# Split operands for the keys and values of a two-layer network's first stage

## The chip, the cores and the metric

One core of a Trainium2 chip runs one program. Its engines work from queues of their own and meet at semaphores: TensorE (PE, its weight loads PEld), VectorE (DVE), ScalarE (ACT), GpSimd (POOL) and SyncE (SP, which here only issues DMAs). The metric is the device time of one execution in microseconds.

## The reference, cut to what matters

Two layers over 4096 tokens of 256 features. Each layer normalises x and adds an attention and a mixture of experts to it. In layer 0 the attention has no softmax, so that keys and values are reduced to K^T V of each head, and each token goes to two of eight experts:

```
xn = layernorm(x)
k = rope(xn @ Wk + bk);  v = xn @ Wv + bv;  q = rope(xn @ Wq + bq)      # 16 heads of 16
attn = (q @ k.T / 4) @ v @ Wo + bo
top2 of xn @ router_w.T;  h = relu(xn @ w1[e])**2;  y = h @ w2[e]       # 8 experts, width 512
x1 = x + attn + sum of the two y by softmax weight
```

rope turns feature pair n of a head by the angle position x 10000^-n, n = 0 to 7. In float32 the sine is 0 from n = 5 on for the positions in use, or too small to count, and the cosine differs from 1 only for n = 0 by what the new kernel keeps. Layer 1 has block attention with softmax, and experts that choose their tokens.

## The kernel before

**Order of the work.** All instructions are written out by hand for each engine in one block; each engine runs its own in order. The stage of this change takes the tokens in 16 pairs of tiles of 128. For pair m, VectorE takes moments (pair_stats, pair_scale, L1593 to L1607), ScalarE normalises (normal, L1243), TensorE transposes into bank 0 (transpose_pair, L722), ScalarE copies the transposed x to SBUF (copy_xT_pair, L1248), TensorE adds biases (L738 and L739, one_s of 64 rows times a bias of 64 rows), values with the router's 8 columns (values, L747, 264 columns) and keys (keys, L754, 256 columns). Each float32 product stands in the trace as two records. ScalarE copies values and logits out of their banks. VectorE rotates the keys straight out of their bank (rotate and rotate_add: L1620 cosine product, L1628 two sine products, L1633 sum), finds the two best experts (top, choose), and with TensorE's running counts (rank) gives each token a slot in the buffer of its expert (place, L1670 and L1674). TensorE adds K^T V two pairs later (key_value, L767). The loops of all engines run over m from 0 to 16, with each step one or more pairs behind the one before it.

**The scatter.** GpSimd writes the normalised rows to the buffer rows_by_expert in DRAM. One half of a pair (scatter_x, L2213 and L2216) is an iota, which writes the row's return address behind the row, and two indirect DMAs, one of each tile. Half k = 1 goes out with the same rows and another address, so it waits until half k = 0 has landed. The order is (0, k0), (1, k0), (0, k1), (2, k0), (1, k1) and so on. Each half waits for its slots. normal for pair m waits, from m = 8 on, for both scatters of pair m - 8, whose rows it overwrites.

**Behind the stage.** VectorE makes the table of row tiles (L1720 to L1748), then rotates the last pair and splits weights. TensorE projects queries in eight groups (project, L801), and between the seventh and the eighth of them transposes the first gathered rows (transpose_rows(0), L865). ScalarE copies each projection out (copy_q, L1271). The experts' products (hidden_pair, L882) come behind the eighth projection's copies. SyncE waits for the tables, then for all scatters (L570), loads the third and fourth q tables, each behind one of GpSimd's query rotations (rotate_q, L2233 to L2237, behind all of its scatters), and then the first row tiles (load_rows, L535 and L537).

**Split weights.** The experts' products use split operands: hi is the value in the format fp32r, lo the rest, and a product is hi hi + lo hi + hi lo, in three passes. W2 is split in the same way, high half on ScalarE (high_w2_0, L1264), low half on VectorE (low_w2_0, L1690): five experts' high and three experts' low halves at pairs 11 to 16, the others behind the stage.

**Loads.** SyncE loads x for pair m + 4 behind the normalisation of pair m, and with each pair from 4 on one weight of 0.5 MB: W2 of the eight experts, then W1. The last five W1 loads go out together, and the constants of layer 1 (1.2 MB) behind them.

Of the kernel before, what the change touches and what calls it, by code (L numbers as in the profile page):

```python
# [29 lines left out]
P = 128  # L30
# [9 lines left out]
JR = HD0 // 2  # L40
NH1, DK = 8, 32
# [45 lines left out]
def two_layers(nc, x, wqkv0, bq0, bkv0, wo0, bo0, rw0, w1_0, w2_0,  # L87
# [11 lines left out]
    with ctx:  # L99
# [48 lines left out]
        v_all = r2[:, :].rearrange("p (h t n) -> p h t n", h=2, t=NT)  # L148
        pid0 = sb("pid0", [P, 1])
# [132 lines left out]
        XP, NX = 4, 8  # L282
        a_xn = work([NX, 2, D + 1], reset=True)
# [6 lines left out]
        kprod, krot, st_ps = sem("k_products"), sem("k_rotated"), sem("ktv_in_psum")  # L290
# [125 lines left out]
        s_ps, mx_r, sub_r, p_r, rc_r = (sem("att_in_psum"), sem("row_max"), sem("shifted"), sem("exp_ready"),  # L416
# [5 lines left out]
        part_r, cnt_ps, cnt_used = sem("counts_ready"), sem("counts_in_psum"), sem("counts_used")  # L422
# [48 lines left out]
        def _(sp):  # L471
# [11 lines left out]
            sp.dma_start(wqkv0_s[:, :, 0:2 * D], wqkv0_v[:, :, D:3 * D]).then_inc(consts, 16)  # L483
            sp.dma_start(wqkv0_s[:, :, 2 * D:KVR], rw0.rearrange("(c p) n -> p c n", p=P)).then_inc(consts, 16)
# [227 lines left out]
        def _(pe):  # L712
# [15 lines left out]

            def biases(m):
# [9 lines left out]
                pe.matmul(bank[1 + m % 2][:, :], one_s[0:64, :], over_mid(bias0_s[0:64, 0:D], 2), start=True, stop=False)  # L739

            def values(m):
                if m == 0:
                    pe.wait_ge(consts, 16 * 2)
                pe.wait_ge(aT_sb, 2 * (m + 1))
                for j in range(2):
                    for c in range(DC):
                        last = pe.matmul(bank[4 + j][:, 0:D + E], xT_of(m, j, c), wqkv0_s[:, c, D:KVR],  # L747
                                         start=False, stop=c == DC - 1)
                last.then_inc(v_ps, 1)

            def keys(m):
                for j in range(2):
                    for c in range(DC):
                        last = pe.matmul(bank[1 + m % 2][:, j * D:(j + 1) * D], xT_of(m, j, c), wqkv0_s[:, c, 0:D],  # L754
                                         start=False, stop=j == 1 and c == DC - 1)
# [60 lines left out]
            def weigh_values(b):  # L816
                pe.wait_ge(kvm_r, b + 1)
                if b == 0:
                    pe.wait_ge(kprod, 3 * NPR)
# [406 lines left out]
        def _(act):  # L1226
# [18 lines left out]

            def copy_xT_pair(m):
# [14 lines left out]
            def high_w2_0(e):  # L1261
                if e == 0:
                    act.wait_ge(w2_in, 16 * E)
                act.activation(w2_hi[:, e, :], r1[:, e, DC * H:2 * DC * H], ACT.Copy).then_inc(w2hi_r, 1)  # L1264
# [37 lines left out]
            act.activation(bias0_s[0:64, :], bias_raw[0:64, :], ACT.Copy).then_inc(bias_r, 1)  # L1302
            normal(0)
            for m in range(NPR + 1):
                if m < NPR:
# [16 lines left out]
            for g in range(1, NQ):  # L1322
# [4 lines left out]
                if g <= 2:  # L1327
                    high_w2_0(E - 3 + g)
# [243 lines left out]
        def _(dve):  # L1572
# [37 lines left out]
            def rotate(m):  # L1610
                dve.wait_ge(k_ps, m + 1)
                if m == 0:
                    dve.wait_ge(w1_in, 16 * 2)
                if m >= 2:
                    dve.wait_ge(st_ps, m - 1)
                if m >= 1:
                    dve.wait_ge(krot, m)
                tb = 2 * m % BT
                kp = bank[1 + m % 2]
                dve.tensor_tensor(a_kr[:, m % 2, :].rearrange("p (j h n) -> p j h n", j=2, n=JR),  # L1620
                                  kp[:, :].rearrange("p (j h n) -> p j h n", j=2, n=JR),
                                  cosk_s[:, tb * JR:(tb + 2) * JR].rearrange("p (j n) -> p j n", j=2).unsqueeze(2)
                                  .broadcast_to([P, 2, 2 * NH0, JR]), ALU.mult).then_inc(kprod, 1)
                k5 = kp[:, :].rearrange("p (j r h n) -> p j r h n", j=2, r=2, n=JR)
                t5 = a_t.rearrange("p (j r h n) -> p j r h n", j=2, r=2, n=JR)
                s4 = sink_s[:, tb * 2 * JR:(tb + 2) * 2 * JR].rearrange("p (j r n) -> p j r n", j=2, r=2)
                for r in range(2):
                    dve.tensor_tensor(t5[:, :, r], k5[:, :, 1 - r],  # L1628
                                      s4[:, :, r, :].unsqueeze(2).broadcast_to([P, 2, NH0, JR]), ALU.mult).then_inc(kprod, 1)

            def rotate_add(m):
                dve.wait_ge(kprod, 3 * (m + 1))
                dve.tensor_tensor(a_kr[:, m % 2, :], a_kr[:, m % 2, :], a_t, ALU.add).then_inc(krot, 1)  # L1633
# [65 lines left out]
            pair_scale(1)  # L1699
# [710 lines left out]
```

## Time and profile before

| | |
|---|---|
| three runs, us | 760.25, 760.42, 761.84 (median 760.42) |
| profiled execution, span | 761.9 us |
| busy: PE, DVE, ACT, POOL | 716.6, 564.2, 438.9, 456.4 us |
| chain of waits by engine | PE 84%, DVE 7%, no wait that the profile shows 3%, ACT 2%, DMA 1%, POOL 1% |
| DMA queues' share of 16 engines | hardware 41.0%, GpSimd's 13.3% |
| granted TensorE clock, mean | 0.988 |

The profiled execution is a single one; its span is its first to its last instruction, and no other time of it is given. The ends of matmuls are modelled, so that records of one engine can overlap; the distance from one start to the next is the better measure there.

### The profile page before, as it was taken

Reading aid. Unit: us, or ns where it says so; the run is one execution under the profiler, and the core shown is the slowest. Engines: PE = TensorE matmul, PEld = TensorE weight load, DVE = VectorE, ACT = ScalarE, POOL = GpSimd, SP = SyncE. Lnnn points to the kernel's source line nnn. Section 1 sums busy time; section 2 is a strip of 40 time slices with the busy share of each in tenths; the row PEclk is TensorE's granted clock in tenths of the full one; section 3 lists DMA queues with packets and bytes.
Section 4 is the critical chain, followed back from the end, with each engine's and each line's share of the span. In section 5 each row is a group of like instructions: output and inputs, shape, how many; then the busy total and the mean of one; then the engine's idle time right before and its main releaser. Section 6 shows DMA issues by size and latency. Waiting matters only on the chain.

```text
span 761.9 us, 19272 instructions
## 1 busy us (share of the span) xinstructions
PE 716.6 (94%) x6112; PEld 631.8 (83%) x6112; DVE 564.2 (74%) x1280; ACT 438.9 (58%) x928; POOL 456.4 (60%) x577
## 2 busy tenths in 40 slices
PE   6999999799999999999998999899999899999994
PEld 4888864699999999999977999777778678888883
DVE  4888874788778887788758886589998766676632
ACT  5444525576776776755526888456677664544411
POOL 3676777889798696988422323024376645665363
PEclk9999999999999999999999999799999999999997
DMA  9799752343454344453168996145457755666342
GB/s 255 209 266 277 210 148 75 90 134 108 132 151 123 112 125 138 124 136 107 48 184 274 300 288 184 29 95 123 107 110 194 222 194 133 147 148 147 54 56 28
DMA packets 151103, 113.96 MB, mean 150 GB/s; under 512 B 59359, under 2 KB 141282, under 8 KB 151012
## 3 DMA queue, kind: packets, MB, share of 16 engines
q1 hardware_dynamic: 137812, 86.94, 41.0%
q0 software_dynamic: 12624, 25.35, 13.3%
q8 instruction: 49, 0.80, 0.4%
q10 hardware_dynamic: 576, 0.53, 0.3%
q14 instruction: 42, 0.34, 0.1%
HBM read 68.68 MB, written 40.80 MB: 144 GB/s over the span
## 4 chain that ended last, share of the span: by engine, by line
PE 84%; DVE 7%; issue 3%; ACT 2%; DMA 1%; POOL 1%; SPq 0%; POOLq 0%; DVEq 0%; ACTq 0%
PE banks L917 13%; PE bank L1173 11%; PE bank L882 11%; PE banks L1184 5%; PE bank L973 5%; PE banks L747 4%; PE banks L812 4%; PE bank L893 4%; PE bank L754 3%; PE bank L1080 3%; PE bank L1063 3%; PE banks L990 3%; PE bank L865 2%; PE bank L1052 2%; PE banks L801 2%
## 5 line engine op out<-in xcount | busy, mean ns | idle before, releaser
L917 PE MATMUL banks<-r_split,rt_split 128*128 x852 | 111.0, 285 | 1.1 <-issue 0.9
L917 PEld LDWEIGHTS banks<-r_split,rt_split 128*128 128x128 f32 x852 | 105.1, 191 | 1.9 <-issue 1.9
L2247 POOL DMA_INDIRECT ults_by_choice_and_token<-rw,y_id x71 | 79.1, 1114 | 45.1 <-ACT rw L1361 34.6
L1173 PE MATMUL bank<-r_split 128*128 128x512 f32 x384 | 89.6, 391 | 1.3 <-issue 1.1
L882 PE MATMUL bank<-wqkv_split,rt_split 128*128 128x256 f32 x560 | 86.9, 286 | 4.2 <-DVE rt_split L1767 4.1
L1173 PEld LDWEIGHTS bank<-r_split 128*128 128x128 f32 x384 | 71.4, 188 | 16.3 <-issue 1.9
L2346 POOL DMA_INDIRECT out_x<-r,idx x32 | 50.2, 1568 | 52.9 <-DVE r L2105 45.2
L882 PEld LDWEIGHTS bank<-wqkv_split,rt_split 128*128 128x128 f32 x560 | 76.0, 189 | 5.9 <-DVE rt_split L1767 5.4
L2216 POOL DMA_INDIRECT rows_by_expert<-rw,slots x64 | 68.0, 1062 | 18.6 <-issue 9.8
L1767 DVE TENSOR_TENSOR rt_split<-r,rt_split 128x512 fp32r<-128x512 f32 x56 | 62.1, 1149 | 18.7 <-ACT rt_split L1290 16.6
L1792 DVE TENSOR_TENSOR rt_split<-rw,rt_split 128x512 fp32r<-128x512 f32 x71 | 63.1, 919 | 6.3 <-ACT rt_split L1354 6.0
L2274 POOL TENSOR_TENSOR rw<-rw,bo_s 128x512 f32<-128x512 f32 x16 | 20.7, 1291 | 58.8 <-DVE rw L1841 54.5
L1539 ACT ACTIVATE r<-bank 128x512 f32<-128x512 f32 x32 | 19.2, 599 | 63.7 <-PE bank L1173 63.7
L1786 DVE TENSOR_TENSOR rw<-rw 128x512 f32<-128x512 f32 x44 | 41.5, 944 | 19.0 <-ACT rw L1343 18.6
L1343 ACT ACTIVATE rw<-bank 128x512 f32<-128x512 f32 x71 | 41.9, 590 | 19.6 <-PE bank L882 11.5
L1354 ACT ACTIVATE rt_split<-rw 128x512 fp32r<-128x512 f32 x71 | 41.3, 618 | 17.9 <-DVE rw L1786 17.9
L1184 PE MATMUL banks<-r_split 128*128 128x256 f32 x384 | 48.4, 285 | 1.5 <-DVE r_split L2095 0.8
L973 PE MATMUL bank<-rt_split,wqkv_split 128*128 128x256 f32 x384 | 49.3, 283 | 0.3 <-ACT r L1418 0.3
L1184 PEld LDWEIGHTS banks<-r_split 128*128 128x128 f32 x384 | 46.7, 192 | 2.4 <-DVE r_split L2095 1.2
L973 PEld LDWEIGHTS bank<-rt_split,wqkv_split 128*128 128x128 f32 x384 | 46.3, 188 | 1.0 <-issue 0.7
L1290 ACT ACTIVATE rt_split<-r 128x512 fp32r x56 | 32.3, 624 | 24.8 <-PE bank L882 24.7
L2304 POOL DMA_INDIRECT r<-rows_layer,idx x32 | 35.8, 1118 | 16.8 <-issue 16.5
(275 smaller groups left out, 1759.3 us busy)
## 6 DMA issues: line engine op xcount, KB each, us to landing
rt<-in_w SPq DMA_DIRECT2D x24, 512.0 KB, 4.8
rw<-rows_by_expert SPq DMA_DIRECT2D x71, 128.0 KB
r<-in_w SPq DMA_DIRECT2D x16, 512.0 KB, 7.4
rt<-ults_by_choice_and_token SPq DMA_DIRECT2D x32, 256.0 KB, 4.1
rw<-in_x SPq DMA_DIRECT2D x16, 256.0 KB, 4.8
rw<-in_sin_q SPq DMA_DIRECT2D x32, 128.0 KB
rw<-x_layer SPq DMA_DIRECT2D x16, 256.0 KB
x_plus_bias<-rw SPq DMA_DIRECT2D x16, 256.0 KB, 3.5
```

What stands on the lines that cost most here:

```text
L882: last = pe.matmul(bank[1 + b][:, k * 2 * P:(k + 1) * 2 * P], w[:, c, o:o + P], x[d % 2][:, c, :], start=n == 0, stop=n == 3 * DC - 1)
L917: last = pe.matmul(bank[6 + t % 2][:, 0:D], hidden_T(h, t, c), w[:, ds(e2, 1), o + c * D:o + (c + 1) * D], start=n == 0, stop=n == 3 * HC - 1)
L973: last = pe.matmul(bank[banks[b]][:, j % 2 * D:(j % 2 + 1) * D], w[:, c, j * P:(j + 1) * P], x[:, v.k % 2, c, :], start=k == 0, stop=k == ...
L1173: last = pe.matmul(bank[2 * (hb % 2) + k][:, :], w[:, o:o + P], x[:, s.par, c, :], start=n == 0, stop=n == 3 * DC - 1)
L1184: last = pe.matmul(bank[6 + i % 2][:, 0:D], h[:, s.par, c, i * P:(i + 1) * P], w[s.par][:, o:o + D], start=c == 0 and n == 0, stop=c == HC ...
L1343: act.activation(c_r[:, t % 2, :], bank[1 + t % 2][:, :], ACT.Relu).then_inc(relu_sb, 1)
L1767: dve.tensor_tensor(c_w1lo[:, c, :].unsqueeze(1), r1[:, ds(e1, 1), c * H:(c + 1) * H], c_w1hi[:, c, :].unsqueeze(1).bitcast(F32), ALU.subt ...
L1786: dve.tensor_tensor(c_sq[:, t % 2, :], c_r[:, t % 2, :], c_r[:, t % 2, :], ALU.mult).then_inc(sq_r, 1)
L1792: dve.tensor_tensor(c_lo[:, t % XB, :, :].rearrange("p c n -> p (c n)"), c_sq[:, t % 2, :], c_hi[:, t % XB, :, :].rearrange("p c n -> p (c ...
L2216: pool.indirect_dma_start(xs0_d[:, :], bass.IndirectOffsetOnAxis(slots0_v[:, k, GT * g + j:GT * g + j + 1], 0), a_xn[:, g % NX, j, :], Non ...
L2247: pool.indirect_dma_start(y0_d[:, :], bass.IndirectOffsetOnAxis(y_id[:, t:t + 1].bitcast(I32), 0), c_y[:, t % XB, :], None, bounds_check=l ...
L2346: pool.indirect_dma_start(out[:, :], bass.IndirectOffsetOnAxis(idx1[:, e * TE + i:e * TE + i + 1], 0), f_y[s.par][:, i, :], None, bounds_c ...
```

## The change

From pair 2 on (NF = 2) keys and values are made of split operands. ScalarE writes the high half of the transposed x (high_xT_pair), VectorE the low half out of the same bank (low_xT_pair), and the next transposes wait for it. The weights of keys, values and router are loaded to another place (wkv_raw) and split once, by ScalarE behind copy_values(0) and by VectorE ahead of rotate(0). Three products over 128 features take the place of one float32 product. Keys are copied out of their bank by ScalarE (copy_keys), and VectorE rotates the copy: sine products over 5 of 8 feature pairs (JS), a cosine product over one (JC), and a sum over 5. place(m) still stands behind rotate(m). The biases use all 128 rows, with rows of zeros. W2's halves are all split behind the stage, two of ScalarE's behind each of the query copies 1 to 4. SyncE loads W2 with two pairs of three, all W1 together behind the last pair, and layer 1's constants once the last keys are made, since the split weights lie in their place. In layer 1 two waits of VectorE use its common semaphore in place of semaphores of their own.

```diff
+JS, JC = 5, 1
+        wkv_raw = r2[:, 0:DC * KVR].rearrange("p (c n) -> p c n", c=DC)
+        wkv_hi, wkv_lo = wq1_lo[:, :, 0:KVR], wq1_hi[:, :, 0:KVR]
...
+        NF = 2
...
             for m in range(XP, NPR):
                 load_pair(m)
                 e = m - XP
-                if e < E:
-                    load_w2_0(e)
-                else:
-                    load_w1_0(e - E)
+                if e % 3 != 2:
+                    load_w2_0(e - e // 3)
...
-            for e in range(NPR - XP - E, E):
+            for e in range(E):
                 load_w1_0(e)
+            sp.wait_ge(k_ps, NPR)
...
+                if m > NF:
+                    pe.wait_ge(axlo_r, m - NF)
...
+            def products(m, j):
+                if m < NF:
+                    return [(xT_of(m, j, c), wkv_raw[:, c, :], c == DC - 1) for c in range(DC)]
+                hi, lo = (v[:, m % 2, :, j * P:(j + 1) * P] for v in (a_xhi, a_xlo))
+                return [(x[:, c, :], w[:, c, :], c == DC - 1 and w is wkv_lo)
+                        for c in range(DC) for x, w in ((hi, wkv_hi), (lo, wkv_hi), (hi, wkv_lo))]
...
-                    pe.wait_ge(kprod, 3 * (m - 1))
+                    pe.wait_ge(k_sb, m - 1)
                 for j in range(2):
-                    pe.matmul(bank[4 + j][:, 0:D + E], one_s[0:64, :], bias0_s[0:64, D:KVR], start=True, stop=False)
+                    pe.matmul(bank[4 + j][:, 0:D + E], one_s, bias0_s[:, D:KVR], start=True, stop=False)
...
             for m in range(NPR + 1):
+                if NF <= m < NPR:
+                    high_xT_pair(m)
+                if m >= 2:
+                    copy_keys(m - 2)
                 if m < NPR:
                     copy_xT_pair(m)
...
+                if m == 1:
+                    act.activation(wkv_hi, wkv_raw, ACT.Copy).then_inc(wkv_r, 1)
                 if m + 2 < NPR:
                     root(m + 2)
-                if m >= 11:
-                    high_w2_0(m - 11)
+            copy_keys(NPR - 1)
             copy_q(0)
...
-                if g <= 2:
-                    high_w2_0(E - 3 + g)
+                if g <= 4:
+                    high_w2_0(2 * g - 2)
+                    high_w2_0(2 * g - 1)
...
             def rotate(m):
-                dve.wait_ge(k_ps, m + 1)
+                dve.wait_ge(k_sb, m + 1)
...
                 for r in range(2):
+                    mark(dve.tensor_tensor(k_t[:, :, r], k5[:, :, 1 - r, :, 0:JS],
+                                           s4[:, :, r, 0:JS].unsqueeze(2).broadcast_to([P, 2, NH0, JS]), ALU.mult))
+                marked()
+                k4 = a_kr[:, m % 2, :].rearrange("p (j h n) -> p j h n", j=2, n=JR)[:, :, :, 0:JC]
+                mark(dve.tensor_tensor(k4, k4, cosk_s[:, tb * JR:(tb + 2) * JR].rearrange("p (j n) -> p j n", j=2)
+                                       [:, :, 0:JC].unsqueeze(2).broadcast_to([P, 2, 2 * NH0, JC]), ALU.mult))
...
+                if m == 2:
+                    dve.wait_ge(wkv_r, 1)
+                    dve.tensor_tensor(wkv_lo, wkv_raw, wkv_hi.bitcast(F32), ALU.subtract).then_inc(wkv_r, 1)
                 if m >= 2:
                     rotate(m - 2)
                     place(m - 2)
+                if NF <= m < NPR:
+                    low_xT_pair(m)
...
-                if 13 <= m < NPR:
-                    low_w2_0(m - 13)
...
-            for e in range(3, E):
+            for e in range(E):
                 low_w2_0(e)
```

## Rows read from the trace of the kernel before

**Rows 1.** Chain that ended last: start us, us, what.
```profile
125.94 5.15 PE banks L801 x12
131.09 0.68 issue
...
151.27 0.60 issue
```

**Rows 2.** Timeline of SyncE's DMA issues: start us, us, queue, line, out<-in, count.
```profile
64.09 3.10 SPq L494 DMA_DIRECT2D r<-in_w  x5
...
122.73 0.34 SPq L543 DMA_DIRECT2D rw<-in_cos_q  x1
...
127.69 0.36 SPq L535 DMA_DIRECT2D rw<-rows_by_expert  x1
```

**Rows 3.** Timeline of GpSimd: [idle before it, and what ended that].
```profile
24.59 0.13 POOL L2213 IOTA rw<- 128x2 int32 x1 [1.95 <-DVE slots L1674]
...
30.64 0.99 POOL L2216 DMA_INDIRECT rows_by_expert<-rw,slots  x1 [0.28 <-POOL rw L2213]
31.94 1.34 POOL L2216 DMA_INDIRECT rows_by_expert<-rw,slots  x1 [0.30 <-issue]
...
116.09 0.13 POOL L2213 IOTA rw<- 128x2 int32 x1 [2.49 <-DMA rows_by_expert<-rw,slots]
...
117.88 1.95 POOL L2216 DMA_INDIRECT rows_by_expert<-rw,slots  x1 [0.30 <-issue]
...
120.40 1.42 POOL L2234 TENSOR_TENSOR rw<-r,rw 128x128 f32<-128x128 f32 x1
```

**Rows 4.** Waits, first 190 us: us in total, times, longest us.
```profile
POOL rw L2213 <- DMA rows_by_expert<-rw,slots: 6.6, 5, 2.9
```

**Rows 5.** The page's groups: busy us, mean ns of one, idle before.
```profile
L2216 POOL DMA_INDIRECT rows_by_expert<-rw,slots x64 | 68.0, 1062 | 18.6 <-issue 9.8
```

**Rows 6.** Timeline of TensorE over one pair of tiles.
```profile
50.43 0.51 PE L738 MATMUL banks<-rt_split 64*128 64x264 f32 x2
50.78 0.39 PE L739 MATMUL bank<-rt_split 64*128 64x512 f32 x1
51.10 2.05 PE L747 MATMUL banks<-wqkv,r 128*128 128x264 f32 x8
52.98 1.89 PE L754 MATMUL bank<-wqkv,r 128*128 128x256 f32 x8
54.71 0.38 PE L767 MATMUL bank<-rt 128*128 128x128 f32 x2
...
56.21 0.51 PE L738 MATMUL banks<-rt_split 64*128 64x264 f32 x2
```

**Rows 7.** Timeline of TensorE in layer 1: split products of 264 columns.
```profile
477.35 3.07 PE L990 MATMUL banks<-wqkv_split,rt_split 128*128 128x264 f32 x24
```

**Rows 8.** Windows, one pair: length, busy PE, PEld, DVE, ACT, POOL (count); clock, DMA.
```profile
26.80:32.60 5.80, 5.80 (x38) 5.04 (x37) 4.65 (x24) 2.43 (x6) 4.61 (x7) 1.00 0.61 195
```

**Rows 9.** Groups of VectorE by shape, first 190 us.
```profile
L1628 DVE TENSOR_TENSOR rt<-bank,rt 128x256 f32<-128x256 f32 x32 | 11.9, 413 | 0.0
L1633 DVE TENSOR_TENSOR rt<-rt 128x512 f32<-128x512 f32 x16 | 10.9, 684 | 0.0
...
L1772 DVE TENSOR_TENSOR wqkv_split<-bank,wqkv_split 128x512 fp32r<-128x512 f32 x4 | 2.8, 691 | 5.0 <-ACT wqkv_split L1278 4.9
```

**Rows 10.** Timeline of VectorE behind the stage: low halves of W2.
```profile
115.49 6.02 DVE L1690 TENSOR_TENSOR r_split<-r,r_split 128x1024 fp32r<-128x1024 f32 x5
```

**Rows 11.** Windows of 2 us in layer 1, columns as in rows 8.
```profile
488.00:490.00 2.00, 1.23 (x16) 1.12 (x15) 1.53 (x6) 0.77 (x2) 0.00 (x0) 0.50 0.65 98
```

**Rows 12.** Chain that ended last, at the program's start.
```profile
6.93 1.08 PE bank L722 x4
...
9.18 3.82 PE banks L747 x8
...
17.37 1.98 PE banks L747 x8
```

More of the change, by code:

```diff
@@ L148, in two_layers @@
         v_all = r2[:, :].rearrange("p (h t n) -> p h t n", h=2, t=NT)
+        wkv_raw = r2[:, 0:DC * KVR].rearrange("p (c n) -> p c n", c=DC)
+        wkv_hi, wkv_lo = wq1_lo[:, :, 0:KVR], wq1_hi[:, :, 0:KVR]
+        a_xhi, a_xlo = (r2s[:, o:o + 4 * 2 * P].rearrange("p (b c n) -> p b c n", b=2, c=DC)
+                        for o in (NT * D - 16 * P, NT * D - 8 * P))
         pid0 = sb("pid0", [P, 1])
@@ L735, in biases @@
                 if m >= 2:
-                    pe.wait_ge(kprod, 3 * (m - 1))
+                    pe.wait_ge(k_sb, m - 1)
                 for j in range(2):
-                    pe.matmul(bank[4 + j][:, 0:D + E], one_s[0:64, :], bias0_s[0:64, D:KVR], start=True, stop=False)
-                pe.matmul(bank[1 + m % 2][:, :], one_s[0:64, :], over_mid(bias0_s[0:64, 0:D], 2), start=True, stop=False)
+                    pe.matmul(bank[4 + j][:, 0:D + E], one_s, bias0_s[:, D:KVR], start=True, stop=False)
+                pe.matmul(bank[1 + m % 2][:, :], one_s, over_mid(bias0_s[:, 0:D], 2), start=True, stop=False)
             def values(m):
@@ L743, in values @@
                     pe.wait_ge(consts, 16 * 2)
-                pe.wait_ge(aT_sb, 2 * (m + 1))
+                if m < NF:
+                    pe.wait_ge(aT_sb, 2 * (m + 1))
+                else:
+                    pe.wait_ge(axlo_r, m - NF + 1)
+                if m == NF:
+                    pe.wait_ge(wkv_r, 2)
                 for j in range(2):
-                    for c in range(DC):
-                        last = pe.matmul(bank[4 + j][:, 0:D + E], xT_of(m, j, c), wqkv0_s[:, c, D:KVR],
-                                         start=False, stop=c == DC - 1)
+                    for x, w, end in products(m, j):
+                        last = pe.matmul(bank[4 + j][:, 0:D + E], x, w[:, D:KVR], start=False, stop=end)
                 last.then_inc(v_ps, 1)
@@ L752, in keys @@
                 for j in range(2):
-                    for c in range(DC):
-                        last = pe.matmul(bank[1 + m % 2][:, j * D:(j + 1) * D], xT_of(m, j, c), wqkv0_s[:, c, 0:D],
-                                         start=False, stop=j == 1 and c == DC - 1)
+                    for x, w, end in products(m, j):
+                        last = pe.matmul(bank[1 + m % 2][:, j * D:(j + 1) * D], x, w[:, 0:D],
+                                         start=False, stop=j == 1 and end)
                 last.then_inc(k_ps, 1)
@@ L1244, in normal, with high_xT_pair, copy_keys @@
                                    bias=a_nm[:, m % 2, j:j + 1], scale=a_rs[:, m % 2, j:j + 1]).then_inc(xn_r, 1)
+            def high_xT_pair(m):
+                act.wait_ge(aT_ps, 2 * (m + 1))
+                if m >= 2:
+                    act.wait_ge(k_ps, m - 1)
+                act.activation(a_xhi[:, m % 2, :, :], bank[0][:, :].rearrange("p (c n) -> p c n", c=DC), ACT.Copy)\
+                   .then_inc(axhi_r, 1)
+            def copy_keys(m):
+                act.wait_ge(k_ps, m + 1)
+                if m >= 2:
+                    act.wait_ge(st_ps, m - 1)
+                act.activation(a_kr[:, m % 2, :], bank[1 + m % 2][:, :], ACT.Copy).then_inc(k_sb, 1)
             def copy_xT_pair(m):
@@ L1618, in rotate @@
                 tb = 2 * m % BT
[L1619 to L1624, printed above, removed]
@@ new lines, in rotate, with low_xT_pair @@
+                mark(dve.tensor_tensor(k4, k4, cosk_s[:, tb * JR:(tb + 2) * JR].rearrange("p (j n) -> p j n", j=2)
+                                       [:, :, 0:JC].unsqueeze(2).broadcast_to([P, 2, 2 * NH0, JC]), ALU.mult))
+            def rotate_add(m):
+                marked()
+                k4 = a_kr[:, m % 2, :].rearrange("p (j h n) -> p j h n", j=2, n=JR)[:, :, :, 0:JS]
+                dve.tensor_tensor(k4, k4, k_t.rearrange("p j r h n -> p j (r h) n"), ALU.add).then_inc(krot, 1)
+            def low_xT_pair(m):
+                dve.wait_ge(axhi_r, m - NF + 1)
+                dve.wait_ge(aT_sb, 2 * (m + 1))
+                if m >= 2:
+                    dve.wait_ge(k_ps, m - 1)
+                dve.tensor_tensor(a_xlo[:, m % 2, :, :], bank[0][:, :].rearrange("p (c n) -> p c n", c=DC),
+                                  a_xhi[:, m % 2, :, :].bitcast(F32), ALU.subtract).then_inc(axlo_r, 1)
@@ L1699, in _ @@
             pair_scale(1)
+            k_t = a_t[:, 0:4 * NH0 * JS].rearrange("p (j r h n) -> p j r h n", j=2, r=2, n=JS)
             dve.wait_ge(made, 3)
@@ L1903, in judge @@
                 dve.wait_ge(cnt_ps, r + 1)
-                dve.tensor_scalar(missed[:, :], bank[3][:, D:D + 1], CAP - 0.5, bit_f[:, ds(r, 1)],
-                                  ALU.is_lt, ALU.mult).then_inc(cnt_used, 1)
-                dve.wait_ge(cnt_used, r + 1)
+                link(dve.tensor_scalar(missed[:, :], bank[3][:, D:D + 1], CAP - 0.5, bit_f[:, ds(r, 1)],
+                                       ALU.is_lt, ALU.mult))
                 dve.scalar_tensor_tensor(thr[:, :], thr[:, :], bit_i[:, ds(r + 1, 1)], missed[:, :],
```

31 lines of the change are left out of this document (14 added, 17 removed).

## The prediction

> **What bounds the kernel now.** The page's busy shares come first: TensorE holds 94% of the span and the chain of waits runs over it for 84%, so one would read the whole kernel as TensorE-bound, the first stage too. The chain where that stage's work ends says more: TensorE finishes its query projections at 131.09, waits 0.68, and only then transposes the first gathered rows [rows 1]. That wait has nothing to do with TensorE. SyncE loads those rows from the buffer that GpSimd fills, and SyncE's queue shows when: it gets to the third q table at 122.73 and to the first row tile at 127.69 [rows 2]. Before that it stood in two waits, for all scatters and for GpSimd's first query rotation, which is queued on GpSimd behind the last scatter. GpSimd's own timeline is therefore the third view [rows 3]: the second scatter half starts at 24.59, and from there it runs with hardly a gap to the last issue, 117.88 + 1.95 = 119.83. That is 31 halves in 95.24 us. An undisturbed half is an iota 0.15, a gap 0.28, an issue 0.99, a gap 0.30 and an issue 0.98: 2.70, 84 us in all. The other 11 us are waits for the landing of an earlier scatter, 6.6 us in five places with 2.9 the longest [rows 4], and stretched issues, the 1.34 at 31.94 and the 1.95 at 117.88 among them: the 64 take 68.0 us, 5.3 more than 64 x 0.98 [rows 5].
>
> So two chains run beside each other in the first 131 us, TensorE's and GpSimd's. They reach the row transposes 0.68 us apart, GpSimd's last. A faster TensorE alone moves nothing.
>
> **TensorE's part of the change.** One pair of tiles takes 56.21 - 50.43 = 5.78 us; values are 52.98 - 51.10 = 1.88 of it, keys 54.71 - 52.98 = 1.73 [rows 6]. From pair 2 on these 16 records (8 products in two passes each) become 24 split products. 24 of that kind, with 264 columns, took 3.07 with a tail of about 0.28 on the last, so 2.79 / 23 = 0.121 each [rows 7]: 24 x 0.121 = 2.91. Biases over 128 rows drop the change of row count ahead of the values; I take 0.1 (bounds 0 and 0.25). 5.78 - 3.61 + 2.91 - 0.1 = 4.98 us a pair, if VectorE keeps up.
>
> VectorE is busy 4.65 of a pair's 5.80 [rows 8]. It loses a product over 512 columns out of a bank (about 0.69), two over 256 (0.41 each) and an add over 512 (0.68) [rows 9]: 2.19. It gets two sine products over 160 columns (0.30 each, below the 0.41), a cosine over 64 (0.2), an add over 320 (0.48) and the low half of x (0.69): 1.97. So 4.4 busy, with waits perhaps 4.9, as long as TensorE's pair. ScalarE gains two copies of a bank, at 0.7 each, over its 2.43 [rows 8]: 3.8. I take 5.0 a pair, so 0.8 less in each of 13 pairs: TensorE reaches the row transposes some 10.5 us earlier, near 120.5. W2's split, now behind the stage (16 operations of about 1.2, half on ScalarE between query copies, half on VectorE), ends near 118 by my count and delays no projection past 120.5. But the transposes stand ahead of the last projection in the queue and wait for rows: this gain does not arrive.
>
> **GpSimd's chain, term by term.**
> *Start.* place(0) and place(1) give the slots. Ahead of place(0) VectorE now splits the weights over 1040 columns, 1.2 us as for 1024 in [rows 10], and the rotation between them is 0.4 shorter. That rotation also waits for keys copied by ScalarE, queued there behind the high half of pair 2; place, the router's choice and thus GpSimd stand behind it. By my count the split covers this wait. **+0.8** (0 to +3, if the cover fails).
> *Landings.* Fewer weight bytes per pair early (two of three pairs carry a 0.5 MB W2) should shrink the small waits to some 0.3. The 2.9 came beside five W1 loads issued together at 64.09 [rows 2] and the late constants; now eight W1 loads go out together near 59.5 and the constants leave for the stage's end, so the burst has about the same bytes: 2.9 to 5.8, I take 3.3. The last wait, 2.49 [rows 3], came as rows of zeros were stored beside the last scatters; these stores come 10 us earlier: 0.3. 6.6 becomes 3.9: **-2.7** (-6.6 to +3).
> *Issues blocked in the stage.* The issue at 31.94 took 1.34, its neighbour 0.99 [rows 3]; it starts inside an add of two SBUF operands, L1633 [rows 9], and its excess ends with that. About 3.8 of the 5.3 us are of this kind. The new rotation has more operations with two SBUF operands, but short ones (0.2 to 0.5): about 2.0. **-1.8** (-3.8 to +1).
> *Issues blocked in the tail.* Five W2 halves on VectorE from 115.49 to 121.5 [rows 10] cost 1.1 in the last scatter and 1.0 in the rotation at 120.40, which takes 1.42 [rows 3]. Now eight lie at about 103.5 to 118, 9.6 us of VectorE beside some ten issues: 2.1 per 6 us makes 3.2. Scatters **+2.1** (-1.1 to +5), rotation **-0.9** (-1.0 to 0).
> Rows then come 2.5 us earlier.
>
> The Trainium skill's page "SBUF — State Buffer", section "Who interferes with whom", lets an operation with two SBUF inputs contend with GpSimd instructions that read SBUF, and infers that tensor_tensor spares descriptor generation. The trace differs from that inference: 1.34 and 1.95 us for an issue of 0.98. By the inference the three blocked terms would fall away, and the sum would be 0.6 higher.
>
> **The clock.** TensorE now stands idle from about 120.5 to 129. In a stretch with pauses the granted clock was 0.50, the lower of the two levels [rows 11]. What that costs shows at the start: the first matmul came at 6.93, the eight records of values(0) took 3.82, those of values(1) 1.98 [rows 12]. Behind the new idle time come four transposes (1.08 at the lower clock, so some 0.5 at the higher [rows 12]) and a projection, 8 of the 12 records in 5.15 or 3.43 us [rows 1]; the next step of the chain needs this projection's copies. All of it slow would be +3.9; at the start the full rate was back at 13.0, 6 us after the first matmul. **+2.5** (0 to +3.9). SyncE is then ahead of TensorE by that much, so waits for rows like the 0.60 at 151.27 [rows 1] shrink: **-0.8** (0 to -1.9).
>
> The Trainium skill's page "TensorE: Matmul & The Clock Gate", table of "Why this matters for your kernels", warns of idle gaps between bursts of matmuls, which bring half clock back. The trace agrees (0.50), and the rule speaks against this change: without it the sum would be 2.5 lower.
>
> *At nothing:* the semaphores of judge and of the row maximum, whose waits stand behind finished work as before; the late constants behind keys(15), used hundreds of us later; SyncE's first q tables behind them, there some 10 us before the scatters end; the wait of the transposes for the low half of the pair before, which VectorE has 2 us earlier.
>
> **Sum.** +0.8 - 2.7 - 1.8 + 2.1 - 0.9 + 2.5 - 0.8 = -0.8 us. The profiled execution spans 761.9, nothing around it is given, and it lies 1.5 over the runs' median: 761.1 there, 759.6 beside the median of 760.42. Less than 0.2%, 1.5 us, a measurement of this kernel can't tell from no change.
>
> **Rivals.**
> *Landings come in time* (0.24): the early waits, the burst's and the last all fall away, 3.9 beyond the sum: 755.7, or 757 with half of it. For it: fewer bytes early. Against: the burst stays.
> *The stage's gain arrives* (0.08): GpSimd falls to its floor, 25.4 + 84 = 109.4 instead of 119.83. Then TensorE's 120.5 is the bound and the clock doesn't fall: 760.4 - 10.5 = 750. Against it: landings and blocked issues would have to vanish together.
> *The burst lengthens the scatters* (0.24): slower. A landing is needed two halves after its issue ended, 5.4 us; while eight loads fill the queues it comes late again every second pair. One more 2.9 and none of the 0.8 given back: 759.6 + 3.7 = 763.3. It decides once the last issue ends after 119.8. For it: 2.9 beside five loads. Against: total bytes are the same.
> *The split doesn't pay on TensorE* (0.04): products of 264 columns at 0.18, as the two of the biases take 0.35 from 50.43 to 50.78 [rows 6]. A pair then takes 24 x 0.06 more, 6.4, and TensorE is 8 later than now: 768. [rows 7] speak against it.
> My forecast, near cancelling, has 0.40; a tenth of that lies beyond 1.5 us on either side.
>
> **Numbers.** Faster 0.24 + 0.08 + 0.04 = 0.36, slower 0.24 + 0.04 + 0.04 = 0.32, same 0.32. The range leaves out the cases at 750 and 768 and a little at both sides: 754.5 to 764.5. The forecast's own range is 758.5 to 761.5.
>
> **What would show it.** A pair near 5.0 us, products at 0.121; GpSimd's second half near 25.4, its last issue's end near 118; TensorE idle 8 us or more ahead of the row transposes, 0.50 granted there and a projection of 5 us or more behind it; stretched scatter issues beside W2's halves. If the last issue's end moves by over 3 us, the time goes with it. If the transposes no longer wait for rows, my reading of the bound is wrong.

## The result, and the profile after

The changed kernel takes 758.79 us (median of 20 runs, 755.45 to 762.92); the kernel before, run beside it on the same chip, 761.86. The ratio is 0.9963 with a 95% interval of 0.9949 to 0.9976: 0.37% or 2.8 us faster. Forecast were 759.6 us and, at 0.36, 0.32 and 0.32, hardly a direction. The profiled execution spans 758.6 us (before: 761.9).

TensorE first, one pair of tiles in its timeline (lines have moved: biases L756 and L757, values L770, keys L776):

```profile
51.17 0.50 PE L756 MATMUL banks<-rt_split 128*128 128x264 f32 x2
51.51 0.39 PE L757 MATMUL bank<-rt_split 128*128 128x512 f32 x1
51.73 1.62 PE L770 MATMUL banks<-wqkv_split,r_split 128*128 128x264 f32 x12
53.19 1.59 PE L776 MATMUL bank<-wqkv_split,r_split 128*128 128x256 f32 x12
54.62 0.38 PE L789 MATMUL bank<-rt 128*128 128x128 f32 x2
...
56.04 0.50 PE L756 MATMUL banks<-rt_split 128*128 128x264 f32 x2
```

A pair takes 56.04 - 51.17 = 4.87 us; in [rows 6] it took 5.78. The 24 split products take 54.62 - 51.73 = 2.89, so 0.12 each, as in [rows 7].

The shorter rotation rests on the reference's angles, and these are position x 10000^-2n for feature pair n, not 10000^-n. For n = 1 it is below 0.0001, and its cosine is 1 in float32; that is why a cosine product over one pair (JC) is enough. From n = 5 on 10000^2n is beyond float32, and the sine is 0.

The chain that ended last, where the stage's work ends (start, us, what):

```profile
113.15 5.16 PE banks L823 x12
...
118.34 1.27 ACT r L1307 x2
...
119.70 0.46 POOL rw L2283
...
120.98 0.42 POOL rw L2284
...
121.42 0.33 SPq L551
...
123.76 0.36 SPq L543
...
124.30 1.71 DMA y_id<-rows_by_expert
126.01 1.77 issue
127.78 1.09 PE bank L887 x4
128.87 3.38 PE bank L823 x4
132.25 1.73 PE banks L823 x4
```

TensorE's projections now end at 118.31; in [rows 1] it was 131.09. The row transposes start at 127.78, 4.0 us earlier than before and not 12.8: TensorE no longer sets them. The chain runs over four products of GpSimd's second query rotation (119.70 to 121.40), over SyncE's fourth q table, which waits for them (L551), the x tile behind it, the row loads (L543), their landing, and back to TensorE.

From the rotation the view leads further back to ScalarE's copies of TensorE's last projection (118.34). That link is inferred, and by the program it isn't one: the second rotation needs the queries of the first projection, its q table and the first rotation's sum. GpSimd starts it 0.17 us behind that sum (118.81 + 0.72 = 119.53), as in experiment 3, where the same view names the sum.

GpSimd's timeline ahead of that:

```profile
25.01 0.13 POOL L2263 IOTA rw<- 128x2 int32 x1 [1.87 <-DVE slots L1721]
...
105.09 1.95 POOL L2266 DMA_INDIRECT rows_by_expert<-rw,slots  x1 [0.30 <-issue]
...
110.26 1.83 POOL L2266 DMA_INDIRECT rows_by_expert<-rw,slots  x1 [0.28 <-POOL rw L2263]
...
113.81 1.92 POOL L2266 DMA_INDIRECT rows_by_expert<-rw,slots  x1 [0.28 <-POOL rw L2263]
116.04 0.97 POOL L2266 DMA_INDIRECT rows_by_expert<-rw,slots  x1 [0.30 <-issue]
...
118.81 0.72 POOL L2287 TENSOR_TENSOR r<-rw 128x256 f32<-128x256 f32 x1
119.70 0.46 POOL L2283 TENSOR_TENSOR rw<-r,rw 128x128 f32<-128x128 f32 x1 [0.17 <-ACT r L1307]
```

The last issue ends at 117.01, 2.8 us earlier than in [rows 3]. Waits for a landing are 4.0 us in five places, the longest 1.5; [rows 4] had 6.6. The 64 issues take 67.2 us, against 68.0 in [rows 5].

Windows of 5 us show the clock (length; busy PE and its count; granted clock; DMA share; GB/s):

```profile
120.00:125.00 5.00, 0.00 (x0) 0.68 0.47 135
125.00:130.00 5.00, 2.22 (x6) 0.50 0.34 81
130.00:135.00 5.00, 3.97 (x7) 0.79 0.46 125
135.00:140.00 5.00, 3.92 (x32) 1.00 0.38 105
140.00:145.00 5.00, 3.30 (x17) 0.73 0.29 71
```

In TensorE's idle time the clock falls to 0.50. The same place in the chain of the kernel before:

```profile
131.76 0.63 PE bank L865 x4
132.39 1.72 PE bank L801 x4
134.11 1.73 PE banks L801 x4
```

The transposes behind the idle time take 1.09 instead of 0.63 and the last projection 3.38 + 1.73 = 5.11 instead of 3.45. At 140 to 145 the clock is low a second time, and the 24 products of the second pair of hidden units, which start at 141.70, take 4.64 instead of 3.09.

### The profile page after: what moved, and what is told of

Read it like the earlier page. It is cut to its first block, busy times and chain, and to the rows that moved or that the text cites. A ratio compares the mean times of both kernels' runs of the same rounds, so it can differ in the third digit from the quotient of the medians.

```text
span 758.6 us, 19586 instructions
## 1 busy us (share of the span) xinstructions
PE 705.8 (93%) x6224; PEld 631.0 (83%) x6224; DVE 560.0 (74%) x1295; ACT 453.2 (60%) x959; POOL 454.6 (60%) x577
## 4 chain that ended last, share of the span: by engine, by line
PE 85%; DVE 6%; issue 3%; ACT 2%; DMA 1%; POOL 1%; SPq 0%; POOLq 0%; ACTq 0%; DVEq 0%
PE banks L939 13%; PE bank L1195 11%; PE bank L904 11%; PE banks L1206 5%; PE bank L995 5%; PE banks L834 4%; PE bank L915 4%; PE bank L1102 3%; PE banks L770 3%; PE bank L1085 3%; PE banks L823 3%; PE banks L1012 3%; PE bank L776 3%; PE bank L1074 2%; PE bank L887 2%
## 5 line engine op out<-in xcount | busy, mean ns | idle before, releaser
L904 PE MATMUL bank<-wqkv_split,rt_split 128*128 128x256 f32 x560 | 88.5, 290 | 3.9 <-DVE rt_split L1818 3.8
L904 PEld LDWEIGHTS bank<-wqkv_split,rt_split 128*128 128x128 f32 x560 | 77.6, 193 | 5.9 <-DVE rt_split L1818 5.7
L2266 POOL DMA_INDIRECT rows_by_expert<-rw,slots x64 | 67.2, 1051 | 18.6 <-issue 9.8
L1818 DVE TENSOR_TENSOR rt_split<-r,rt_split 128x512 fp32r<-128x512 f32 x56 | 59.8, 1108 | 20.0 <-ACT rt_split L1326 20.0
```

The lines of the kernel that those rows point to most:

```text
L904: last = pe.matmul(bank[1 + b][:, k * 2 * P:(k + 1) * 2 * P], w[:, c, o:o + P], x[d % 2][:, c, :], start=n == 0, stop=n == 3 * DC - 1)
L1818: dve.tensor_tensor(c_w1lo[:, c, :].unsqueeze(1), r1[:, ds(e1, 1), c * H:(c + 1) * H], c_w1hi[:, c, :].unsqueeze(1).bitcast(F32), ALU.subt ...
L2266: pool.indirect_dma_start(xs0_d[:, :], bass.IndirectOffsetOnAxis(slots0_v[:, k, GT * g + j:GT * g + j + 1], 0), a_xn[:, g % NX, j, :], Non ...
```

## The experiments

Each ratio is to the kernel before, run beside it on the same chip. Medians of the kernel before were between 760.7 and 762.0 there, so ratios are compared, not medians.

**1. No pair split.** One constant: the number of pairs whose keys and values use whole operands.

```diff
-        NF = 2
+        NF = NPR
```

Expected: 

> The changed kernel with no pair's keys and values split (the weights are still split once); all its other edits stay. My theory, that GpSimd's scatters set the end of the stage: TensorE reaches the row transposes at about 130 instead of standing idle from 118.3 on, rows come at 125 to 128, the clock does not fall there, and the time is within 1.5 us of the changed kernel's (758.8), so 757.5 to 760.3. The rival, that the 2.8 us come from TensorE's quicker products: back to the kernel before, 761 to 763.

Measured: 761.01 us, ratio 0.9986 (0.9965 to 1.0008). The median is at the lower edge of the rival's range, but the interval takes in no change at all and overlaps that of the change, so the time decides nothing. The trace says more. A pair takes 5.50 us here, so of the 0.91 us that a pair has lost the split products are 0.63, and the biases over 128 rows with the other edits 0.28. TensorE's projections end at 125.2, not at 130, and it still stands idle before the transposes:

```profile
129.51 0.63 PE L887 MATMUL bank<-ident,rw 128*128 128x128 f32 x4 [4.30 <-issue]
129.98 3.05 PE L823 MATMUL bank<-r,wqkv 128*128 128x512 f32 x4
```

So with whole products too the rows come last, and the 6.9 us by which the split brings TensorE's projections forward (125.2 to 118.3) are not shown to be worth anything in this queue. The clock, which was expected to hold, was 1.00 at the transposes and fell right behind them, to 0.64 from 130 to 132 and 0.51 from 132 to 134. Three of the second rotation's four products, beside W2's low half, took 1.2 to 1.4 us here instead of 0.45, and the landing waits were 5.6 us.

**2. The gap filled.** Unread products ahead of the transposes, in a free bank:

```diff
                 if g == NQ - 1:
+                    pe.wait_ge(kvm_r, NB)
+                    for _ in range(20):
+                        pe.matmul(bank[6][:, 0:D], ident[:, :], wo0_s[:, 0, :], start=True, stop=True)
                     transpose_rows(0)
```

Expected: 

> The changed kernel with 20 products of 256 columns (0.43 us each, 8.6 us in all), whose result nobody reads, ahead of the row transposes. My theory, that the idle time of 9.48 us costs the clock: transposes back at 0.63 us, the last projection back at about 3.5 us from 5.1, so 2.1 us earlier there, and if the slow second pair of hidden units (4.64 against 3.09) belongs to it another 1.5; some of it is lost to waits for rows: 755.5 to 757.5. Rival A, that later waits for rows take all of it: 758.8, with short transposes. Rival B, that the second slow stretch has another cause: only the first 2.1 goes, and 24 products of the second pair still take over 4 us.

Measured: 757.41 us, ratio 0.9942 (0.9921 to 0.9962); the intervals of this run and of the change overlap, so the 1.6 us between them are likely and not settled. The clock's part shows in TensorE's timeline:

```profile
116.77 8.80 PE L949 MATMUL banks<-wo_s,ident 128*128 128x256 f32 x40
125.41 0.60 PE L887 MATMUL bank<-ident,rw 128*128 128x128 f32 x4
125.84 1.88 PE L823 MATMUL bank<-r,wqkv 128*128 128x512 f32 x4
127.56 1.88 PE L823 MATMUL banks<-r,wqkv 128*128 128x512 f32 x4
...
137.05 3.10 PE L904 MATMUL bank<-wqkv_split,rt_split 128*128 128x256 f32 x24 [2.22 <-DVE rt_split L1821]
```

With the gap filled the clock is 1.00 from 120 to 140, the transposes take 0.60 and the projection's records 1.88 each; the idle time did cost 2.1 us at this place. (In this execution the rows were also there at least 2.4 us earlier than in the changed kernel's, 125.41 against 127.78, so its span says nothing of the price.) The second low stretch is gone as well, but experiments 7 and 9 show that it also comes without such a gap.

**3. W2's low half held back**, on VectorE, until the first query rotation has its products:

```diff
-            for e in range(E):
-                low_w2_0(e)
             dve.wait_ge(top_de, 2)
...
             dve.drain().then_inc(table_r, 1)
+            dve.wait_ge(qprod, 1)
+            for e in range(E):
+                low_w2_0(e)
             low_rows_T(0)
```

Expected: 

> The changed kernel with the low half of W2 on VectorE held back until GpSimd's first query rotation has its products, so that no split runs beside the scatters. My theory: the three stretched issues of the tail (1.19, 1.95, 1.83, 1.92 us) are 0.98 each, the last issue ends near 114 instead of 117.0, the rows are issued near 120.8 instead of 123.8, and the time falls by 1.5 to 2.9 us: 756 to 757.3. Rival A, that the issues are stretched by something else (landings, ScalarE's halves): they stay long and the time stays at 758.8. Rival B, that the scatter then waits longer for landings and gives the time back: issues of 0.98, but waits of 2 us or more between them.

Measured: 762.36 us, ratio 1.0001 (0.9984 to 1.0018): the whole gain of the change is lost, which no theory had said. GpSimd's timeline gives both halves of the answer:

```profile
110.06 0.99 POOL L2267 DMA_INDIRECT rows_by_expert<-rw,slots  x1 [0.28 <-POOL rw L2264]
111.36 0.98 POOL L2267 DMA_INDIRECT rows_by_expert<-rw,slots  x1 [0.30 <-issue]
112.36 0.47 POOL L2284 TENSOR_TENSOR rw<-r,rw 128x128 f32<-128x128 f32 x1
...
114.12 1.77 POOL L2288 TENSOR_TENSOR r<-rw 128x256 f32<-128x256 f32 x1
116.06 1.22 POOL L2284 TENSOR_TENSOR rw<-r,rw 128x128 f32<-128x128 f32 x1 [0.17 <-POOL r L2288]
117.25 1.43 POOL L2285 TENSOR_TENSOR rw<-r,rw 128x128 f32<-128x128 f32 x1
...
120.03 1.43 POOL L2285 TENSOR_TENSOR rw<-r,rw 128x128 f32<-128x128 f32 x1
```

and SyncE's waits and issues the consequence:

```profile
SPq L551 <- POOL rw L2285: 5.7, 1, 5.7
```

```profile
123.83 0.36 SPq L543 DMA_DIRECT2D rw<-rows_by_expert  x1
```

The reader is to see three things. The tail's last six issues, beside no W2 half, are 0.97 to 1.00 again, and all 64 take 64.0 us instead of 67.2, so the halves had stretched them. The last issue ends at 112.34, 4.7 us earlier than in the changed kernel. And the first row load comes at 123.83, where it was 123.76: the rows don't wait for the last scatter but for the second rotation's products, and these now stand beside W2, 1.22 to 1.43 each. What the scatters gave, the rotations took: the first one's sum is 1.77 instead of 0.72, the second one's four products are 5.4 instead of 1.7, together 4.8 us.

Why the time is longer than the changed kernel's, with rows no later, the traces show in part. Of the 3.1 us between the two profiled executions 2.25 are there at the layer's last transposes (376.13 against 373.88): 0.75 is a projection that was longer at the lower clock (5.86 against 5.11), 1.0 a wait ahead of the transposes at 193.12, for which the view names no releaser. The rest is open.

**4. The order of weight loads of the kernel before**, in the changed kernel (a W2 with each of eight pairs, four W1 with the next four, four behind them).

Expected: 

> The changed kernel with the order of weight loads of the kernel before: one W2 with each of eight pairs, four W1 with the next four, four W1 after them. My theory, that the order and the lighter early traffic brought the waits for landings from 6.6 to 4.0 us: they go back up to 5 to 6.6, and rows and time come 1 to 2.6 us later, 759.8 to 761.4. The rival, that the shorter waits come from elsewhere (the stage's shorter pairs, the late constants): waits of 4 us or less and 758.8.

Measured: 758.61 us, ratio 0.9956 (0.9938 to 0.9974), as the change; waits for landings 2.6 us in three places. With the old order they did not go back up, so nothing here puts their shortening down to the order.

**5. Rows ahead of two tables**, in SyncE's queue:

```diff
-            for i in range(2, 4):
-                load_tables(i)
-                load_xq(i)
             for t in range(XB):
                 load_rows(t)
+            for i in range(2, 4):
+                load_tables(i)
+                load_xq(i)
```

Expected: 

> The changed kernel with SyncE's queue in another order: the first four row tiles are loaded straight behind the wait for all scatters, ahead of the third and fourth q table and their x tiles, which wait for GpSimd's first two query rotations. My theory, formed from the run with W2's low half held back: what the row transposes wait for is not the last scatter but the second rotation's products, which stand behind it on GpSimd. Rows are then issued near 118 instead of 123.8, TensorE's idle time falls from 9.5 to 3 to 4 us, the transposes come near 122, and the time falls by 3 to 6 us: 753 to 756. The rival, that the rows have to wait for the scatters' landing until 123 anyway: 758.8.

Measured: 756.41 us, ratio 0.9937 (0.9914 to 0.9960). The rows are issued at 118.59 and the transposes come at 122.48, as expected, 5.3 us earlier than in the changed kernel. Of that some 0.26%, 2.0 us, is kept by the two ratios, and their intervals overlap. TensorE's timeline shows where the rest went:

```profile
122.48 1.09 PE L887 MATMUL bank<-ident,rw 128*128 128x128 f32 x4 [4.16 <-issue]
...
138.14 1.08 PE L887 MATMUL bank<-ident,rw 128*128 128x128 f32 x4 [5.07 <-issue]
```

The third pair of tiles waits 5.07: its loads stand behind the next two tables, which wait for the third and the fourth rotation. And the third rotation had itself waited 6.57 us on GpSimd for its table, which now stands behind the first four rows: the reordering moved the wait as much as it removed it.

**6. Both.** Rows ahead of two tables, and W2's low half held back.

Expected: 

> The same reordered queue, and W2's low half on VectorE held back until the first rotation has its products. Theory: the scatters end near 113 to 114, rows are issued near 115, the transposes come at 119, at once behind TensorE's projections (118), and the stretched rotations now stand on no path: 1 to 3 us below the run with the reordered queue alone, 751 to 754. Rival, that the stretched rotations are waited for later (the attention units want their queries) or the row loads get no earlier: no less than with the reordered queue alone.

Measured: 758.19 us, ratio 0.9961 (0.9947 to 0.9974). The rows are issued at 115.34 and the transposes come at 119.29, but the third ones at 137.41 behind a wait of 6.16, 0.7 us earlier than in experiment 5. It is the expected rival: beside W2 the second rotation's products take 1.23 to 1.43, the third rotation starts 2.9 us earlier than in experiment 5 (124.99 against 127.89) and its first product takes 1.26, and so the table that waits for it, ahead of the third rows, goes out at 128.41, only 1.2 us earlier.

**7. Rows ahead of two tables, in the kernel before.**

Expected: 

> The kernel before with the same reordering of SyncE's queue. Theory of two chains: TensorE is the bound there at once, its projections end at 131.09 and the transposes start at 131.76 now, so no more than 0.7 us can come back: 761 to 762 beside 762.0. The rival, that the kernel before too had its time in this queue and TensorE's projections only filled it: 3 to 6 us less, 756 to 759.

Measured: 760.76 us, ratio 0.9999 (0.9983 to 1.0014). The rows are issued at 119.88, 7.8 us earlier than in [rows 2], and it is worth nothing, as the first theory said, for TensorE has its projections until then:

```profile
125.64 5.31 PE L801 MATMUL banks<-r,wqkv 128*128 128x512 f32 x12
130.79 0.60 PE L865 MATMUL bank<-ident,rw 128*128 128x128 f32 x4
...
142.67 4.54 PE L882 MATMUL bank<-wqkv_split,rt_split 128*128 128x256 f32 x24 [2.47 <-DVE rt_split L1767]
```

The last line shows the second low stretch, in a kernel whose TensorE had no gap ahead of the transposes.

**8. The next rows ahead too.** Row tiles 4 and 5 are put ahead of tables 4 and 5, once as it is and once with 8 unread products in the gap.

Expected of the first: 

> The changed kernel with SyncE's queue reordered further: row tiles 0 to 3 straight behind the scatters, then the third and fourth q table, then row tiles 4 and 5, and only then the next two tables. With tiles 0 to 3 alone the first transposes came 5.3 us earlier (122.48), but the third pair of tiles then waited 5.07 us behind tables that wait for rotations, so only some 1.5 us were kept at 143. My theory, that the gain is given back in this queue: the wait of 5.07 goes (tiles 4 and 5 are issued near 128), the third transposes come at 133 to 135 instead of 138, and the time falls by 2 to 4 us against that run: 752.5 to 755. The rival, that a later wait in the same queue (tiles 6 and 7, behind tables 6 and 7) takes it: 756 to 757.

Expected of the second: 

> The same queue, and 8 unread products of 256 columns (3.4 us) in TensorE's remaining gap ahead of the first row transposes. Theory of the clock: transposes of 0.63 instead of 1.09 and a last projection of 3.5 instead of about 4.4, so 1 to 1.5 us below the same queue without them, if no later wait for rows takes it. The rival: the same time as without them.

Measured: 761.33 us, ratio 0.9984 (0.9964 to 1.0004), and 759.98 us, ratio 0.9979 (0.9955 to 1.0003). Both gave back what they had won. The rival had the mechanism right, though its 756 to 757 were too low. In the first:

```profile
133.68 4.63 PE L906 MATMUL bank<-wqkv_split,rt_split 128*128 128x256 f32 x24 [2.07 <-DVE rt_split L1820]
...
148.38 1.08 PE L889 MATMUL bank<-ident,rw 128*128 128x128 f32 x4 [6.34 <-issue]
```

The second pair of hidden units starts 8.0 us earlier than in the changed kernel, and the fourth transposes then wait 6.34 for tiles 6 and 7, which stand behind tables 6 and 7, tile 7 behind one more. The wait has moved on by one turn, with the lower clock behind it. In the second the 8 products did not close the gap: 2.02 us were left, the transposes took 0.63, but the projection behind them 5.3.

**9. Every row tile two steps earlier.** In the loop over the steps of the first layer, and the 8 products in the gap; then the same queue in the kernel before, and in the changed kernel without the products.

```diff
-                if t < ST0:
-                    load_rows(t)
+                if t + 2 < ST0:
+                    load_rows(t + 2)
```

Expected with the products: 

> As the one before, and every later row tile of the first layer is put into SyncE's queue two steps earlier, ahead of the q tables of two steps. If the rest of the gain is lost to rows that stand behind tables: no wait for rows on TensorE up to 200 us, and 1 to 3 us less than the one before, 749 to 753. The rival, that the loads then wait for free row buffers and hold up the tables, so that the rotations come late for the attention units: slower than the one before by 1 us or more.

Expected in the kernel before: 

> The kernel before with SyncE's queue in the order of the fastest run so far (row tiles 0 to 3 straight behind the scatters, every later one two steps earlier, ahead of the tables), and no unread products. Theory of two chains: TensorE's projections still end at 131 there, so only the 0.68 ahead of the first transposes and the later waits for rows (3.2 us in all in its profile) can go: 758.5 to 761, ratio 0.996 to 0.999. The rival, that the 11 us of the fastest run are the queue's and not the change's: 750 to 753, ratio below 0.988.

Expected without the products: 

> The changed kernel with the same queue, without the 8 unread products. Theory of the clock: a gap of about 4 us stands ahead of the first transposes again, they take 1.09 and the last projection over 4 us, so this is 1 to 2.5 us slower than with the products (750.85): 752 to 753.5. The rival, that a gap of 4 us costs nothing that is kept: 750.9.

Measured: with the products 750.85 us, ratio 0.9849 (0.9818 to 0.9881). In the kernel before 758.70 us, ratio 0.9965 (0.9946 to 0.9985). Without the products 751.60 us, ratio 0.9882 (0.9860 to 0.9903); what the products are worth stays open, for the intervals overlap, and in the profiled execution of the last one the rows came so early (114.33) that the gap was 1.08 us and the clock did not fall behind it. With the products, TensorE's timeline up to the layer's end has no wait above 1.45 us left:

```profile
122.43 0.63 PE L889 MATMUL bank<-ident,rw 128*128 128x128 f32 x4 [0.61 <-issue]
...
132.51 0.63 PE L889 MATMUL bank<-ident,rw 128*128 128x128 f32 x4 [1.07 <-issue]
134.53 3.09 PE L906 MATMUL bank<-wqkv_split,rt_split 128*128 128x256 f32 x24 [1.39 <-DVE rt_split L1823]
```

The queue's order alone is worth 0.35% in the kernel before, the change alone 0.37%, both without any products 1.18%. They are worth more together than apart, as two chains that hold each other up would have it: the queue alone leaves TensorE its projections (experiment 7), the change alone leaves TensorE 9.48 us idle.

## Why the prediction was right, and where it was not

**The frame held.** Two chains run beside each other; TensorE's gain of the stage was to be swallowed by the other. TensorE's pair of 5.0 us was 4.87, its projections ended at 118.3 where 120.5 was forecast, and it then stood idle for 9.48 us. Where the gain went is shown: with the queue reordered (experiment 9) the last group of products with the attention matrices of the first layer starts at 392.09 with the 8 products in the gap, 8.8 us earlier than in the changed kernel (400.90), and the time falls to 750.85. That is near the 750 of the rival "the stage's gain arrives", but reached another way: not by shorter scatters but by taking the rotations off the path to the rows. The queue's own gain and the products are in it too.

**The bound was named too firmly.** "A faster TensorE alone moves nothing" rested on 0.68 us in one execution. Experiment 7 shows that in the kernel before TensorE ends last as soon as GpSimd's chain is a little quicker: rows 7.8 us earlier are worth nothing there. So a quicker GpSimd chain could not have gained by itself either; the two were nearly equal, and the change gained because TensorE's chain moved out of the way, down to the other one. In the two profiled executions TensorE is ahead by 4.0 us at the first transposes, by 1.9 behind the low clock (138.73 against 140.59, the third transposes), by 3.2 at the layer's last transposes (373.88 against 377.11), as fewer waits for rows give some back, and by 3.3 at the end. How much of it is the split products and how much the other edits is not shown (experiment 1).

**A link of the chain was misread.** The prediction saw that SyncE's queue stood for all scatters and for the first rotation. The second rotation's products stand there as well, through the fourth q table. Experiment 3 shows that this is the end of the chain: the last issue moved by 4.7 us and the row loads by nothing. The statement that the time goes with the last issue's end does not hold beyond the point where the rotations' wait ends last; the 3.2 us put down to stretched issues in the tail are not 3.2 us of time that can be had by removing them.

**Term by term**, from the two profiled executions:

- *A pair*: the products were sized right (2.89 beside 2.91); the biases with the other edits were 0.28 (experiment 1), beyond the bounds of 0 to 0.25.
- *Start* +0.8 was +0.4 (24.59 to 25.01).
- *Landings* -2.7 was -2.6, and that is luck. The three profiled executions with the stage of the kernel before (it and experiments 7 and 9) waited 6.6, 3.7 and 3.5 us, 4.6 in the mean; the seven with the stage of the changed kernel (it, experiments 2, 5 and 8, and 9 with and without products) waited 1.4 to 4.0, 2.7 in the mean. The 6.6 was a high one. The reasons given were not borne out: no wait is above 1.5 where the burst was to cost 3.3, and with the old order of loads the waits were 2.6.
- *Issues blocked in the stage* -1.8: the 64 issues exceed 64 x 0.98 = 62.7 by 4.5 us, of which the tail's four (1.19, 1.95, 1.83, 1.92) are 3.0, so the stage has 1.5 left of 3.8: -2.3.
- *Tail* +2.1 was 3.0 - 1.1 = +1.9 (2.1 per 6 us makes 3.4 for 9.6 us, not 3.2).
- *Rotation* -0.9 was 0.46 - 1.42 = -1.0. Together these said rows 2.5 us earlier; the first row load came 3.9 us earlier.
- *Clock* +2.5: the transposes and the projection cost 0.46 + 1.66 = 2.1, and experiment 2 takes these away. The prediction read this price at the program's start, where the records took twice as long but the view shows a granted clock of 1.00; behind the gap of 9.48 both agree, 0.50 and 1.09.
- *Give-back of waits for rows* -0.8 was mis-sized: those waits were 3.2 us before and are 0.8 beside the long one, so some 1.7 without the 0.68 ahead of the first transposes.
- The second low stretch, 1.55, was in no term.

The sum said -0.8, the median -2.8: a direction of 0.36 against 0.32 that came out right is no proof of the sum. Among the rivals, half of 3.9 beyond the sum is 757.7, not 757.

**The Trainium skill's pages.** "SBUF — State Buffer", section "Who interferes with whom": its rule that an operation with two SBUF inputs contends with GpSimd's reads agrees with experiment 3, 0.45 to 1.43 us for a rotation's product beside W2. Its inference that descriptor generation is spared does not: 1.8 to 1.95 us for an indirect issue beside W2's halves, 0.98 once they are gone. An indirect issue also reads its row numbers (slots) from SBUF, and no run separates that from the descriptors. The prediction's 0.6 by that inference counts a term too many: a rotation's product is no descriptor generation, so only the two terms of blocked issues (-1.8 and +2.1) would fall away, and the sum would be 0.3 lower. The "idle gaps" row of "TensorE: Matmul & The Clock Gate", section "Why this matters for your kernels", agrees with the 0.50 behind the gap of 9.48.

**Left open.** The second low stretch (4.64 for 24 products at 141.70) came in the changed kernel, but also in both variants of the kernel before with a reordered queue (4.54 and 4.62, behind waits of 2.47 and 2.07), and not in the first profile of the kernel before (3.09, behind 2.74). With unread products in the gap it stayed away twice (3.10 behind 2.22, 3.09 behind 1.39) and came once (4.47 behind 2.07). It can't be put down to the change, and no run here says what decides it. The gap ahead of the first transposes is as uneven: behind 4.16 us they took 1.09 (experiment 5), behind 4.30 us 0.63 with the lower clock only behind them (experiment 1).

## What to carry to other kernels

When two chains end within a microsecond of each other, cost both, and expect of a change to one only the distance to the other. Take that distance from more than one execution: here the waits for landings alone differed by 3 us between executions of one and the same stage. Follow the later chain through the queues to its very last link: a load that stands behind another load in one queue inherits its wait, and here two table loads tied the first rows to a rotation that has nothing to do with them. Moving a few loads in such a queue pushes the wait to the next turn (experiments 5 and 8); it paid when the whole loop was shifted (experiment 9).

## What the runs showed of the hardware that was not expected

GpSimd's products of 128x128 took 0.45 us alone and 1.43 beside VectorE's W2 halves, and the eight halves, which take about 1.2 us each otherwise, took 11.52 us there, 1.44 each, so that the two engines kept the same pace. The waits for a scatter's landing varied from 1.4 to 6.6 us between the fourteen profiled executions, and from 3.5 to 6.6 between three of the same stage. And behind gaps of 1.2 to 2.7 us in front of the second pair of hidden units the granted clock sometimes fell and sometimes did not.
